# Mode analysis of 16 images in steps of four images by eight channels

### Which function is being tuned?

```python
# x: (16, 64, 128, 128) float32, M1 = M2 = 20
x_ht = dht_2d(x)                       # fftn(x).real - fftn(flip(x)).imag over H, W
out_ht[:, :, :M1, :M2] = compl_mul2d(x_ht[:, :, :M1, :M2], w1)
y = gaussian_smoothing_4d(dht_2d(out_ht) / (H * W)) * mask
...                                    # layer 1
```

### Which lines change?

The loop over images is written out as 32 steps, each of eight channels of four images. The row sums of a step are followed by the column sums of the step before; `cols` has two halves. A column sum's weights are padded from 20 to 32 columns, so that four images fill 128 partitions of `xh_ps` and `xh`, copied by one VectorE instruction a step. Every eight steps, one step late, 20 transposes of 128 partitions turn the modes of four images, four to a buffer. There are six load buffers instead of four, and the load of `w1` is issued behind the 65th load of x instead of the 40th.

```diff
-    basis_w = np.stack([c0, -s0, -s1, -c1], 1)
+    basis_w = np.concatenate([np.stack([c0, -s0, -s1, -c1], 1), np.zeros((W, 4, KM - MODES))], 2)
...
-    NX_IN = 4
+    QB = 4
+    NQ = B // QB
+    STEPS = NQ * NL
+    NX_IN = 6
+    UP = 4
...
-        cols = sb("cols", [W, 4, IT, 4, MODES])
-        xh = sb("xh", [MODES, NL, IT, MODES])
+        cols = sb("cols", [W, 2, QB, IT, 4, MODES])
+        xh = sb("xh", [128, NL, IT, MODES])
...
-        raw_ps = [ctx.enter_context(nc.psum_tensor(f"raw_ps{i}", [CI, MODES // 2, MODES], F32)) for i in range(2)]
+        raw_ps = [ctx.enter_context(nc.psum_tensor(f"raw_ps{i}", [CI, UP, QB, KM], F32)) for i in range(2)]
...
-                if b == 4:
+                if n == 2 * QB * NL:
                     sp.wait_ge(op1_stored, 16 * PIECES)
                     sp.dma_start(w1[:], a["w1"].rearrange("i o u v -> i o (u v)")).then_inc(w1_in, 16)
...
+            def sum_cols(step):
+                pe.wait_ge(cols_act, QB * (step + 1))
+                pe.wait_ge(cols_dve, QB * (step + 1))
+                if step >= 2:
+                    pe.wait_ge(xh_kept, step - 1)
+                for k in range(4):
+                    for b in range(QB):
+                        mm = nc.tensor.matmul(xh_ps[step % 2][KM * b:KM * (b + 1)], basis_w[:, k, :], cols[:, step % 2, b, :, k, :],
+                                              start=k == 0, stop=k == 3, skip_group_check=True)
+                mm.then_inc(modes_done, 1)
+
+            def turn(quad):
+                pe.wait_ge(xh_kept, NL * (quad + 1))
+                for m in range(TURNS):
+                    if TURNS * quad + m >= 2:
+                        pe.wait_ge(raw_kept, TURNS * quad + m - 1)
+                    for i in range(UP):
+                        mm = nc.tensor.transpose(raw_ps[(TURNS * quad + m) % 2][:, i].rearrange("i b v -> i (b v)"),
+                                                 xh[:, :, :, UP * m + i].rearrange("v t i -> v (t i)"), ident[:])
+                    mm.then_inc(raw_done, 1)
...
+            for step in range(STEPS):
+                sum_rows(step)
+                if step > NL and step % NL == 1:
+                    turn(step // NL - 1)
+                if step:
+                    sum_cols(step - 1)
+            sum_cols(STEPS - 1)
+            turn(NQ - 1)
...
+                nc.vector.tensor_copy(xh[:, step % NL], xh_ps[step % 2][:]).then_inc(xh_kept, 1)
```

More of the change, by code:

```diff
@@ L138, in constants @@
     ones = np.ones((1, 128))
-    out = dict(basis_h=basis_h, basis_w=basis_w.reshape(W, 4 * MODES), ident=ident,
+    out = dict(basis_h=basis_h, basis_w=basis_w.reshape(W, 4 * KM), ident=ident,
                sm_c=sm_c, lam=np.concatenate([lam, lam], 1), cols_t=cols_t, rows_t=rows_t, pixels=pixels, taps=taps, ones=ones)
@@ L327, in analyse @@
     NL = CI // IT
-    NX_IN = 4
+    QB = 4
[3 more added lines that the diff above has]
+    UP = 4
     F4 = 4 * MODES
-    Q = 32
+    TURNS = MODES // UP
     with ExitStack() as ctx:
@@ L339, in analyse @@
         basis_h = sb("basis_h_sb", [H, NFAST])
-        basis_w = sb("basis_w_sb", [W, 4, MODES])
-        ident = sb("ident_m", [MODES, MODES])
-        cols = sb("cols", [W, 4, IT, 4, MODES])
-        xh = sb("xh", [MODES, NL, IT, MODES])
+        basis_w = sb("basis_w_sb", [W, 4, KM])
+        ident = sb("ident_m", [128, 128])
+        cols = sb("cols", [W, 2, QB, IT, 4, MODES])
+        xh = sb("xh", [128, NL, IT, MODES])
         col_ps = [ctx.enter_context(nc.psum_tensor(f"col_ps{i}", [W, 4, NFAST], F32)) for i in range(4)]
         xh_ps = [ctx.enter_context(nc.psum_tensor(f"xh_ps{i}", [128, IT, MODES], F32)) for i in range(2)]
-        raw_ps = [ctx.enter_context(nc.psum_tensor(f"raw_ps{i}", [CI, MODES // 2, MODES], F32)) for i in range(2)]
+        raw_ps = [ctx.enter_context(nc.psum_tensor(f"raw_ps{i}", [CI, UP, QB, KM], F32)) for i in range(2)]
         full, pair = pair, pair[0:CI]
@@ L349, in analyse @@
         raw = pair[:, :, :, 1, :]
-        raw_v = raw.rearrange("i (h u) v b -> i h u v b", h=2)
         PIECES = 16
@@ L353, in analyse @@
         op1_stored = sem("op1_stored")
-        combined, turned = sem("combined"), sem("turned")
+        combined = sem("combined")
         basis_in, w1_in = sem("basis_in"), sem("w1_in")
@@ L358, in analyse @@
         cols_act, cols_dve = sem("cols_act"), sem("cols_dve")
[L359 to L362, removed]
+        modes_done, xh_kept = sem("modes_done"), sem("xh_kept")
+        raw_done, raw_kept = sem("raw_done"), sem("raw_kept")
         block = ctx.enter_context(nc.Block())
@@ L368, in _ @@
             sp.dma_start(basis_w[:], a["basis_w"].rearrange("w (k v) -> w k v", k=4)).then_inc(basis_in, 16)
[L369 to L379, removed]
-                if b == 4:
+            sp.dma_start(ident[:], a["ident"]).then_inc(basis_in, 16)
+            for n in range(QB * STEPS):
+                step, b = n // QB, n // QB // NL * QB + n % QB
+                t = step % NL
+                if n >= NX_IN:
+                    sp.wait_ge(rows_summed, 2 * (n - NX_IN + 1))
+                sp.dma_start(xin[:, n % NX_IN], a["x"][b, t * IT:(t + 1) * IT].rearrange("i h w -> h i w"))\
+                  .then_inc(x_in[n % NX_IN], 16)
+                if NX_IN <= n < NX_IN + PIECES:
+                    cs = slice((n - NX_IN) * C // PIECES, (n - NX_IN + 1) * C // PIECES)
+                    sp.dma_start(op_d[:, 1, cs].rearrange("p c o -> p (c o)"), ops1[:, cs].rearrange("p c o -> p (c o)"))\
+                      .then_inc(op1_stored, 16)
+                if n == 2 * QB * NL:
                     sp.wait_ge(op1_stored, 16 * PIECES)
@@ L391, in _ @@
         def _(pe):
-            pe.sem_inc(rows_summed, 2 * NX_IN)
-            pe.sem_inc(modes_done, 2)
-            pe.sem_inc(raw_done, 2)
-            pe.wait_ge(basis_in, 48)
[L396 to L430, removed]
+            def sum_rows(step):
+                for b in range(QB):
+                    n = QB * step + b
+                    pe.wait_ge(x_in[n % NX_IN], 16 * (n // NX_IN + 1))
+                    for g in range(2):
+                        if n >= 2:
+                            pe.wait_ge((cols_act, cols_dve)[g], n - 1)
+                        for k in range(4):
+                            mm = nc.tensor.matmul(col_ps[2 * (n % 2) + g][:, k, :], xin[:, n % NX_IN, 4 * g + k, :], basis_h[:],
+                                                  start=True, stop=True)
+                        mm.then_inc(rows_summed, 1)
@@ new lines, in _, with keep_cols @@
+            pe.wait_ge(basis_in, 48)
+            for step in range(STEPS):
[6 more added lines that the diff above has]
+            turn(NQ - 1)
+        def keep_cols(copy, eng, step, g, kept):
+            for b in range(QB):
+                n = QB * step + b
+                eng.wait_ge(rows_summed, 2 * n + g + 1)
+                if b == 0 and step >= 2:
+                    eng.wait_ge(modes_done, step - 1)
+                copy(cols[:, step % 2, b, 4 * g:4 * g + 4].rearrange("w i k u -> w i (k u)"),
+                     col_ps[2 * (n % 2) + g][:, :, 0:F4]).then_inc(kept, 1)
@@ L432, in _, with keep_turned @@
         @block.scalar
         def _(act):
[L434 to L442, removed]
+            def keep_turned(quad):
+                for m in range(TURNS):
+                    act.wait_ge(raw_done, TURNS * quad + m + 1)
+                    nc.scalar.copy(raw[:, UP * m:UP * (m + 1), :, QB * quad:QB * (quad + 1)],
+                                   raw_ps[(TURNS * quad + m) % 2][:, :, :, 0:MODES].rearrange("i u b v -> i u v b")).then_inc(raw_kept, 1)
@@ L444, in _ @@
+            for step in range(STEPS):
+                keep_cols(nc.scalar.copy, act, step, 0, cols_act)
+                if step > NL and step % NL == 1:
+                    keep_turned(step // NL - 1)
+            keep_turned(NQ - 1)
         @block.vector
         def _(dve):
[L446 to L456, removed]
@@ L457, in _, with keep_modes @@
-            dve.wait_ge(raw_kept, 2 * B + 2)
+            def keep_modes(step):
+                dve.wait_ge(modes_done, step + 1)
+                if step >= NL and step % NL == 0:
+                    dve.wait_ge(raw_done, TURNS * (step // NL))
+                nc.vector.tensor_copy(xh[:, step % NL], xh_ps[step % 2][:]).then_inc(xh_kept, 1)
+            for step in range(STEPS):
+                keep_cols(nc.vector.tensor_copy, dve, step, 1, cols_dve)
+                if step:
+                    keep_modes(step - 1)
@@ L459, in _ @@
+            keep_modes(STEPS - 1)
+            dve.wait_ge(raw_kept, TURNS * NQ)
             zero, rest, back = slice(0, 1), slice(1, MODES), slice(MODES - 1, 0, -1)
```

### What did one profiled run look like?

How to read it: one execution, slowest core, us unless ns; L and a number is a source line. 1 busy time by engine, 2 the same in 40 slices (tenths; PEclk the granted TensorE clock), 3 DMA queues, 4 the chain that set the end, 5 groups by cost and what they waited for, 6 DMA issues and landing times.

```text
span 2992.7 us, 82101 instructions
## 1 busy us (share of the span) xinstructions
PE 2761.1 (92%) x35140; PEld 2229.3 (74%) x35140; DVE 1730.8 (58%) x1906; ACT 1577.3 (53%) x3320; POOL 645.8 (22%) x657
## 2 busy tenths in 40 slices
PE   8985888769999999699999999999999999999996
PEld 6485888667777777587777778778778787787773
DVE  7221222555465644366766767667677676676665
ACT  0411111325555555476666666667567576576662
POOL 0000000103453444422222122222122122122220
PEclk9987899669999999899999999999999999999996
DMA  2388666204777768865765865856856766866753
GB/s 50 144 283 204 173 178 175 56 14 191 317 306 303 320 289 341 312 199 177 250 214 172 287 189 178 288 176 191 275 178 198 265 187 186 277 191 207 249 184 143
DMA packets 560473, 637.23 MB, mean 213 GB/s; under 512 B 14213, under 2 KB 473456, under 8 KB 541168
## 3 DMA queue, kind: packets, MB, share of 16 engines
q1 hardware_dynamic: 559548, 629.10, 62.7%
q0 software_dynamic: 608, 3.48, 0.5%
HBM read 380.61 MB, written 251.92 MB: 211 GB/s over the span
## 4 chain that ended last, share of the span: by engine, by line
PE 53%; DMA 3%; SPq 1%; DVE 1%; issue 0%; POOL 0%; ACT 0%; DVEq 0%; ACTq 0%; POOLq 0%
PE z_ps L962 29%; PE z_ps L964 12%; PE out_ps L941 12%; DMA op<-op_scratch 3%; SPq L902 1%; DVE zt L1050 0%; DVE image L1068 0%; POOL xsh L997 0%; SPq L899 0%; SPq L909 0%; ACT zs L1018 0%; PE out_ps L977 0%; DVEq L861 0%; ACT mid L1027 0%; ACTq L861 0%
## 5 line engine op out<-in xcount | busy, mean ns | idle before, releaser
L962 PE MATMUL z_ps<-xsh,op 128*64 128x180 f32 x8192 | 1344.2, 321 | 56.1 <-POOL xsh L997 55.5
L962 PEld LDWEIGHTS z_ps<-xsh,op 128*64 128x64 f32 x8192 | 1093.8, 136 | 258.7 <-issue 195.2
L964 PE MATMUL z_ps<-xs,op 128*64 128x160 f32 x8192 | 1264.6, 313 | 0.0
L1018 ACT ACTIVATE zs<-z_ps,bdw_all 128x198 f32<-128x198 f32 x2048 | 759.2, 423 | 514.2 <-PE z_ps L964 506.9
L964 PEld LDWEIGHTS z_ps<-xs,op 128*64 128x64 f32 x8192 | 900.5, 136 | 0.4
L1050 DVE STREAM_TRANSPOSE zt<-zs 128x704 f32<-128x704 f32 x576 | 803.4, 1445 | 64.6 <-ACT zs L1018 38.5
L997 POOL COPY xsh<-xs 64x640 f32<-64x640 f32 x512 | 364.3, 715 | 1316.8 <-PE z_ps L964 930.3
L1068 DVE TENSOR_TENSOR image<-out_ps,image 128x704 f32<-128x704 f32 (+1 forms) x384 | 298.5, 819 | 336.8 <-PE out_ps L941 336.8
L995 ACT COPY xsh<-xs 64x640 f32<-64x640 f32 x512 | 371.5, 726 | 78.8 <-DMA op<-op_scratch 66.7
L941 PE MATMUL out_ps<-zt,wout_at 32*64 32x352 f32 x8192 | 377.8, 477 | 22.7 <-DVE image L1068 19.1
L809 DVE TENSOR_TENSOR coef_st<-c_ps,bias_f 128x512 f32<-128x512 f32 x360 | 240.0, 689 | 266.5 <-PE c_ps L747 257.8
(11 more groups left out here) (89 smaller groups left out, 1382.4 us busy)
## 6 DMA issues: line engine op xcount, KB each, us to landing
coef_scratch<-coef_st SPq DMA_DIRECT2D x40, 4096.0 KB, 13.0
xs<-coef_scratch SPq DMA_DIRECT2D x256, 640.0 KB, 4.9
op<-op_scratch SPq DMA_DIRECT2D x256, 512.0 KB, 5.9
padded<-in_x SPq DMA_DIRECT2D x128, 512.0 KB, 5.1
out<-image SPq DMA_DIRECT2D x64, 1024.0 KB, 9.7
op_scratch<-region SPq DMA_DIRECT2D x16, 512.0 KB, 7.9
region<-in_w SPq DMA_DIRECT2D x1, 6400.0 KB, 38.1
region<-in_taps POOLq DMA_DIRECT2D x4, 784.0 KB, 7.7
```

What stands on the lines that cost most here:

```text
L962: nc.tensor.matmul(tile[0:PF, :, ts, :], op[k][:, side, at, :], xsh[unit % SR][:, :, :, c], start=side == 0, stop=side == 1, skip_group_ch ...
L964: mm = nc.tensor.matmul(tile[PF:128, :, ts, 0:NJ], op[k][:, side, at, :], xs[k][:, :, :, at], start=side == 0, stop=side == 1, skip_group_ ...
L1018: nc.scalar.activation(zs[u // (UNITS // 2)][:, (u * CB + c) % 32, :], z_ps[bank % 4][:, c % 2 * NCOL:(c % 2 + 1) * NCOL], ACT.Gelu, bias= ...
```

### What were the times without the change?

| | before |
|---|---|
| time, median of 3 runs (lowest to highest) | 2998.32 us (2996.91 to 2999.31) |
| the profiled execution: time, span | 2994.51 us, 2992.7 us |
| granted TensorE clock, mean over the span | 0.949 |
| TensorE busy, share of the span | 2761.1 us, 92% |
| `analyse`: row sums (L404), first to last start | 145.2 to 551.1 us |
| row sums, TensorE busy (2048 passes) | 269.7 us |
| column sums (L412), TensorE busy (1024 passes) | 41.1 us |
| turns (L421), TensorE busy (320 transposes) | 28.0 us |
| one load of x, 512 KB, issue to landing, median | 5.1 us |
| the load of `w1`, 6400 KB, issue to landing | 38.1 us |

### What was expected?

TensorE was taken to bound the analysis of x. The terms -24.6 - 24.3 - 10 - 3 - 10 + 8 gave -64 us, so 2998 - 64 = 2934 us, range 2908 to 2960.

### What happened to the run time?

The kernel now needs 2.8% less time.

The changed kernel took 2914.36 us (median of 4 runs, 2911.96 to 2918.19), the kernel before beside it 2998.48 us (4 runs as well). The ratio is 0.9719, with a 95% interval of 0.9705 to 0.9734. The profiled execution took 2911.96 us with a span of 2910.1 us, 82.6 us less than before.

The account below looks back on a forecast made before the run.

Parts of the forecast that it names:

- the waits: TensorE's idling for VectorE's copies in the analysis of x: 24.6 us ahead of column sums, 24.3 us ahead of turns, both to go.
- the merged turns: Turns of the modes on TensorE: 80 of 128 columns instead of 320 of 20, 0.2 us each, about 10 us saved.
- the loads: DMA in the analysis of x: 3 us saved at the wait for x behind w1, 8 us charged beside the stores.
- denser work: TensorE in the analysis of x: fuller work was to return about 10 us of the time lost to slow clock.
- 412 less 357 us: Analysis of x for 16 images: about 412 us as it lasts, against about 357 us at full pace.
- Six buffers: Wait for x behind the load of w1: 25.5 us before, 22 us expected, entered as 3 us saved.
- Beside the stores DMA leads: Analysis of x, beside the sixteen 512 KB stores: DMA sets the pace there, charged at 8 us.
- The way to slower: Unrolled code fetched by busy DMA engines: 2048 row-sum passes at 150 ns instead of 113, 76 us back, about 3010 us; slower 0.04.

### Why was the prediction right, and which of its terms was too small?

The kernel became 84 us faster (2998.48 to 2914.36 us); 64 were forecast (2934 us), within a range of 2908 to 2960. The main cause is that TensorE no longer waits for VectorE's copies ahead of the column sums and the turns of the modes, and that its clock, which used to fall once per image at the turn, stays full while x is analysed, but for the start and the wait behind the load of `w1`. In the traces of the two kernels the waits are 24.6 + 23.3 = 48 us, the row sums at the better clock 25.6 us, the merged turns 16.6 us, less 8.2 us of longer waits for loads: 82 us. The forecast missed by 20 us, and the time lies near the lower end of its range: the clock gave 15.6 us more than was put down for it and the merged turns 6.6 us more, the loads took 3.2 us more.

- **The waits were read rightly as removed.** The forecast took 24.6 us ahead of the column sums and 24.3 us ahead of the turns; the trace after has none of the first and 1.0 us of the second. But a wait taken off TensorE is not all taken off the end. With the column sums put back into their own step the kernel took 2928.46 us, 14.1 us more, where the wait that came back was 18.4 us: the loads of x had caught up by 5.5 us meanwhile.
- **The clock was the mis-sized term.** The forecast gave denser work 10 us of clock; it was 25.6 us (row sums 269.7 to 244.1 us). Its own working left some 30 us of the stage mostly to slow clock (412 less 357 us, less the 25.5 us wait) and let only a third of it return, without a reason. The granted clock of 0.90 and 0.92 in two stretches had been read as a vague average, not as a fall to half that came back each image at about the same place. At 64 passes in 7.38 us, as in the undisturbed steps of both kernels, 2048 passes take 236 us, so 34 us lay there to be won; 8 us are left, most of them at the start, behind the wait for `w1`, and where row sums come in pieces between waits for loads.
- **The cause of the clock's fall was named loosely ("denser work").** In the kernel before the clock fell in all 15 rounds in which row sums follow a turn. With steps of half an image, thin turns one step late and nothing waiting ahead of them, it fell behind 2 of 14 turns; the kernel took 2930.07 us and the row sums 245.0 us. With each turn directly behind its column sums, so that 1.43 us of waiting stands ahead of it, it fell in 15 of 15 rounds: 2979.70 us and 278.5 us. With the same wait in front of row sums and the turn elsewhere, it fell behind 1 of 15 waits: 2948.54 us and 244.4 us, so that the wait cost 18.5 us and hardly any clock. A wait and thin work side by side bring the fall in every round, either alone seldom. The turn need not always be part of it: in five of the 15 rounds of the kernel before, where a wait of 0.77 us stands ahead of the column sums and one of 1.52 us behind them, the clock was at half before the turn began. That pair of waits without a turn, a single longer wait, and what about the turn matters (its transposes, its 20 columns) were not tried, so what exactly brings the fall stays open.
- **Merging the turns was worth more than forecast.** 80 transposes of 128 columns took 11.4 us, 0.14 us each, not the estimated 0.2, and 16.6 us were saved instead of 10. With the turns put back to 320, one image at a time, and the loads and copies to `xh` in that order too, the kernel was 15.7 us slower (2930.07 us).
- **DMA took back what was forecast in sum (8 us against 5), by another split.** Six buffers were to shorten the wait behind `w1` from 25.5 to 22 us; it was 26.9 us. Two more buffers are worth 3.9 us there (30.8 us with four); that they don't shorten it fits TensorE emptying them sooner (eight loads in 17.1 us instead of 23.6). The load of `w1` also went to another place in the queue, which was not tried by itself. Beside the stores DMA leads, as forecast: ten short waits of 7.4 us together.
- **The way to slower did not open.** The written-out code was to slow a pass to 150 ns by being fetched through busy DMA engines. 64 passes take 7.38 us after as before, with DMA at a share of 0.96, though the DMA queue of instructions moved 0.44 MB from 130 to 560 us instead of 0.03 MB.

### What carries over to other kernels?

Take the work that must wait for another engine's copy one step late, so that the matmuls of the next step cover the copy; price it by the wait's rows, and take off what the loads will ask back. Then look at the granted clock in slices as short as the pattern repeats, not as a mean: a fall that stands at about the same place in every round points to a cause in the code there, and here it was worth as much as either wait. In these runs a pause of TensorE was at its dearest next to thin work; with full matmuls right behind it, it cost little more than its own length.

### What did the runs show of the hardware?

- A wait of 1.43 us followed by 20 transposes of 20 columns (1.79 us) took the clock from 1.00 to 0.50 in 15 of 15 rounds, and the 64 passes of row sums behind them from 7.38 us to between 9.01 and 10.59 us. The wait by itself did so behind 1 of 15, the transposes by themselves behind 2 of 14. 20 merged transposes of 128 columns (2.96 us) between full matmuls left it at 1.00. Waits of 0.63 us ahead of the column sums left it at 1.00 also, outside the start and the wait behind `w1`, but for one step in which TensorE had waited 1.59 us for a load. The Trainium skill (TensorE: Matmul & The Clock Gate, "A second HAM failure mode: psum-queue depth-cycling") says of another kernel that frequent short idles between groups of matmuls make the clock swing between its two levels. The kernel before agrees (a fall in each of 15 rounds, row sums of 269.7 us where their undisturbed pace gives 236); the kernel with a wait of 0.63 us in nearly every step does not swing (244.7 us), so that what stands beside the idle matters as well.
- While stores ran with the loads DMA moved 365 GB/s (160 to 200 us), and TensorE waited at ten of the sixteen loads from 165 to 208 us; with loads alone 251 GB/s at a share of 0.96 kept TensorE fully busy. The Trainium skill (DMA: Bandwidth & Descriptors, "Where 436 GB/s comes from") gives about 358 GB/s as the limit of HBM for one core; the 365 measured here, with one core running, lie 2% above it, so it was no hard limit in this run.
